# Cross-attention and FFN of eight sequences: an earlier first shift, another order within the slots, and the last scores over four banks

## What was changed

- Front: `turn_max(0, 0)` comes right after head 9 instead of head 10, its copy goes ahead of `copy_kq(3)`, and the sync queue sends the shift ahead of `x_all[:, 4:B]`, where ScalarE's queue did. Dummy matmuls are added: 16 ahead of `turn_xn1(2)`, 8 for 6 beside eight heads of slot 0, and 16 over all rows for 10 over half of them ahead of slot 0's scores.
- Slots 2 to 6: the copy of the second turned maxima stands between exponentials 2 and 3 instead of behind 3. Slots 3 to 6: the transposes of `xn2` come ahead of the first half of the down projection, which goes to `ffn_bank` and gets a copy of its own.
- Slot 0: three statistics on VectorE stand two heads later, and GpSimd fills `v_ops[5]` sooner.
- Last slot: scores run over four banks (`last_scores`), times_v of the slot before comes sooner, `gate_up` of b - 2 uses `ffn_bank` and `prep_bank`, and the down projections of b - 3, b - 2 and b - 1 all stand behind the last exponential. The rings of `tanh`, `gated` and `hidden` hold 3 instead of 2.

```diff
             sp.wait_ge(mask_ready, 1)
             spread_mask(sp, 1)
             from_dram(sp, 1, 0)
-            sp.wait_ge(max_t_ready, 1)
+            spread_shift(sp, 0, 0)
             sp.dma_start(x_all[:, 4:B], x[:, 4:B]).then_inc(x_in[3], 16)
...
+        def bank_of_last(k):
+            return (score_bank[0], score_bank[1], max_bank[0], max_bank[1])[k % 4]
...
+            def last_scores(k):
+                n = HEADS * LAST + k
+                if k < 2:
+                    pe.wait_ge(probs_ready, n - 1)
+                elif k < 4:
+                    pe.wait_ge(max_done, HEADS * B)
+                else:
+                    pe.wait_ge(probs_ready, n - 3)
+                if k % HALF == 0:
+                    pe.wait_ge(shift_spread[LAST][k // HALF], 16)
+                for t in range(TT):
+                    mm = pe.matmul(bank_of_last(k)[:, t * S:(t + 1) * S], rows(k_ops, LAST, ROWS)[:, k, t * P:(t + 1) * P],
+                                   rows(q_ops, LAST, ROWS)[:, k, :], start=True, stop=True)
+                mm.then_inc(scores_ready, 1)
...
             project_v(1, score_bank[0])
+            keep_warm(16, pv_bank)
             pe.wait_ge(v_ready, 1)
             turn_xn1(2, post_bank)
...
-                keep_warm_beside(6 if k in (0, 6, 7, 11, 12, 13, 14, 15) else 2, pv_bank)
+                keep_warm_beside(8 if k in (0, 6, 7, 11, 12, 13, 14, 15) else 2, pv_bank)
...
                 if k == 9:
                     pe.wait_ge(part1_done, 1)
                     project_kq(3)
+                    turn_max(0, 0, prep_bank)
...
-                if k == 10:
-                    turn_max(0, 0, prep_bank)
             pe.wait_ge(q_rest, 2)
             pe.wait_ge(v_ready, 4)
-            keep_warm_beside(10, pv_bank)
+            keep_warm(16, pv_bank)
...
                     turn_max_wide(b, 1, post_bank)
-                    project_down(b - 3, 0, prep_bank[:, S:2 * S])
                     turn_xn2(b - 2, prep_bank)
+                    project_down(b - 3, 0, ffn_bank)
                     pe.wait_ge(max_t_ready, 2 * b + 2)
                     turn_pv(b - 1)
...
             b = LAST
-            both(b, 0)
+            for k in range(4):
+                last_scores(k)
+            times_v(b - 1, 3, pv_bank)
             turn_xn2(b - 2, post_bank)
             pe.wait_ge(max_t_ready, 2 * b + 1)
             pe.wait_ge(down_copied, b - 3)
             turn_max(b, 1, prep_bank)
-            times_v(b - 1, 3, pv_bank)
-            both(b, 2)
+            last_scores(4)
+            last_scores(5)
             turn_pv(b - 1)
-            project_down(b - 3, 0, ffn_bank)
-            project_down(b - 3, 1, ffn_bank)
...
             turn_attn(b)
-            project_down(b - 2, 0, pv_bank)
+            project_down(b - 3, 0, pv_bank)
             project_attn(b)
-            project_down(b - 2, 1, pv_bank)
+            project_down(b - 3, 1, pv_bank)
+            pe.wait_ge(hidden_done, CH * (b - 1) + 2)
+            project_down(b - 2, 0, max_bank[0])
+            project_down(b - 2, 1, max_bank[0])
             project_down(b - 1, 0, prep_bank)
+            project_down(b - 1, 1, prep_bank)
             turn_xn2(b, post_bank)
-            project_down(b - 1, 1, prep_bank)
-            pe.wait_ge(probs_ready, HEADS * B)
             project_gate(b, 0, score_bank[0]).then_inc(gate_last, 1)
...
+            copy_max_t(0, 0, prep_bank)
             copy_kq(3)
-            copy_max_t(0, 0, prep_bank)
-            spread_shift(act, 0, 0)
...
                 exp(b, 2)
+                if b >= 2:
+                    copy_max_t(b, 1, post_bank)
                 exp(b, 3)
...
                 if b >= 3:
-                    copy_max_t(b, 1, post_bank)
                     copy_xn2_t(b - 2, prep_bank)
+                    copy_down_half(b - 3)
...
             b = LAST
             exp(b, 0)
             exp(b, 1)
+            exp(b, 2)
+            copy_pv(b - 1)
             copy_xn2_t(b - 2, post_bank)
+            exp(b, 3)
             copy_max_t(b, 1, prep_bank)
-            copy_pv(b - 1)
```

More of the change, by code:

```diff
@@ L36 @@
 PARTS_RING = 4
+GATED_RING = 3
+HIDDEN_RING = 3
 WEIGHT_SCALE = 1.0 / 127.0
@@ L113, in build @@
         attn_t = sb("attn_t", [P, S], F32)
-        tanh = sb("tanh", [P, 2, S], F32)
-        gated = sb("gated", [P, 2, S], F32)
-        hidden = sb("hidden", [P, 2, CH, S], F32)
+        tanh = sb("tanh", [P, GATED_RING, S], F32)
+        gated = sb("gated", [P, GATED_RING, S], F32)
+        hidden = sb("hidden", [P, HIDDEN_RING, CH, S], F32)
         x_in = [sem(f"x_in{i}") for i in range(4)]
@@ L167, in build @@
         max_part1, max_part2 = sem("max_part1"), sem("max_part2")
-        parts_cleared, down_copied, y_added = sem("parts_cleared"), sem("down_copied"), sem("y_added")
+        parts_cleared, down_half_done, down_half_copied = (sem(n) for n in ("parts_cleared", "down_half_done",
+                                                                            "down_half_copied"))
+        down_copied, y_added = sem("down_copied"), sem("y_added")
         block = ctx.enter_context(nc.Block())
@@ L471, in project_down @@
                 for c in range(CH):
-                    mm = pe.matmul(to[:, t * P:(t + 1) * P], hidden[:, b % 2, c, t * P:(t + 1) * P], wff[:, 2 * CH + c],
+                    mm = pe.matmul(to[:, t * P:(t + 1) * P], hidden[:, b % HIDDEN_RING, c, t * P:(t + 1) * P], wff[:, 2 * CH + c],
                                    start=c == 0, stop=c == CH - 1)
@@ L475, in project_down @@
                     mm.then_inc(down_done, 1)
+                elif b < OUTPUTS_ON_POOL:
+                    mm.then_inc(down_half_done, 1)
             def project_down_by_chunk(b, to):
@@ L480, in project_down_by_chunk @@
                     for t in range(TT):
-                        mm = pe.matmul(to[t][:, 0:P], hidden[:, b % 2, c, t * P:(t + 1) * P], wff[:, 2 * CH + c],
+                        mm = pe.matmul(to[t][:, 0:P], hidden[:, b % HIDDEN_RING, c, t * P:(t + 1) * P], wff[:, 2 * CH + c],
                                        start=c == 0, stop=c == CH - 1)
@@ L608, in _ @@
                         pe.wait_ge(part1_done, 6)
+                    if b >= 3:
+                        pe.wait_ge(down_half_copied, b - 2)
                     project_gate_up(b - 2, 0, ffn_bank)
@@ L649, in _ @@
                 if b >= 3:
-                    project_down(b - 3, 1, prep_bank[:, S:2 * S])
+                    project_down(b - 3, 1, prep_bank)
                 if b >= 2:
@@ L660, in _ @@
             turn_max(b, 1, prep_bank)
-            times_v(b - 1, 3, pv_bank)
-            both(b, 2)
+            last_scores(4)
+            last_scores(5)
             turn_pv(b - 1)
-            project_down(b - 3, 0, ffn_bank)
-            project_down(b - 3, 1, ffn_bank)
-            both(b, 4)
+            pe.wait_ge(hidden_done, CH * (b - 2))
+            project_gate_up(b - 2, 0, ffn_bank)
+            last_scores(6)
+            last_scores(7)
             turn_attn(b - 1)
-            pe.wait_ge(max_done, HEADS * B)
@@ L669, in _ @@
-            project_gate_up(b - 2, 0, max_bank[0])
-            both(b, 6)
+            times_v(b, 0, pv_bank)
             project_attn(b - 1)
[L672 to L675, removed]
+            last_scores(8)
+            last_scores(9)
+            pe.wait_ge(max_t_ready, 2 * b + 2)
+            project_gate_up(b - 2, 1, prep_bank)
+            last_scores(10)
+            last_scores(11)
@@ L676, in _ @@
+            times_v(b, 1, pv_bank)
+            pe.wait_ge(hidden_done, CH * (b - 2) + 1)
             project_gate_up(b - 2, 2, ffn_bank)
-            both(b, 10)
+            last_scores(12)
+            last_scores(13)
             turn_xn2(b - 1, post_bank)
-            times_v(b, 1, pv_bank)
-            both(b, 12)
+            pe.wait_ge(hidden_done, CH * (b - 2) + 2)
             times_v(b, 2, prep_bank)
-            both(b, 14)
+            last_scores(14)
+            last_scores(15)
@@ L683, in _ @@
             turn_pv_half(b, 0)
-            pe.wait_ge(hidden_done, CH * (b - 2) + 1)
-            project_gate_up(b - 1, 0, max_bank[0])
+            pe.wait_ge(hidden_done, CH * (b - 2) + 3)
+            project_gate_up(b - 1, 0, ffn_bank)
             times_v(b, 3, prep_bank)
-            pe.wait_ge(hidden_done, CH * (b - 2) + 2)
-            project_gate_up(b - 1, 1, max_bank[1])
+            project_gate_up(b - 1, 1, max_bank[0])
             turn_pv_half(b, 1)
-            pe.wait_ge(hidden_done, CH * (b - 2) + 3)
@@ L691, in _ @@
-            project_gate_up(b - 1, 2, ffn_bank)
+            project_gate_up(b - 1, 2, max_bank[1])
             turn_attn(b)
-            project_down(b - 2, 0, pv_bank)
+            project_down(b - 3, 0, pv_bank)
             project_attn(b)
-            project_down(b - 2, 1, pv_bank)
+            project_down(b - 3, 1, pv_bank)
+            pe.wait_ge(hidden_done, CH * (b - 1) + 2)
```

(84 more changed lines are left out.)

## What the kernel has to compute

```python
def attention(query, key, value, mask):
    Q, K, V = heads(query @ w_q.T), heads(key @ w_k.T), heads(value @ w_v.T)
    scores = jnp.einsum('bhtd,bhsd->bhts', Q, K) / np.sqrt(DK)
    scores = jnp.where(m, scores, -jnp.inf)
    attn = jax.nn.softmax(scores, axis=-1)
    return merge(jnp.einsum('bhts,bhsd->bhtd', attn, V)) @ w_o.T

x = x + attention(layernorm(x), ctx_1024, ctx_1024, mask)
y = layernorm(x)
x = x + (silu(y @ wg.T) * (y @ wu.T)) @ wd.T
```

## Baseline

| what | value |
|---|---|
| time, median of 3 runs | 170.38 us |
| profiled execution: its own time | 169.66 us |
| profiled execution: span | 167.7 us |
| PE busy | 153.7 us (92%) |
| DVE busy | 131.3 us (78%) |
| ACT busy | 113.6 us (68%) |
| POOL busy | 62.7 us (37%) |
| chain that ended last, PE | 64% |
| chain that ended last, DVE / ACT / issue | 11% / 9% / 7% |

### Its profile

The page is one execution under the profiler, slowest core; times in us unless marked ns, Lnnn a source line. Parts: engine busy times, 40 slices in busy tenths (PEclk is TensorE's granted clock), DMA queues, the critical chain, the costliest instruction groups (busy, mean ns, idle before and its releaser), DMA issues.

```text
span 167.7 us, 4268 instructions
## 1 busy us (share of the span) xinstructions
PE 153.7 (92%) x1598; PEld 97.3 (58%) x1598; DVE 131.3 (78%) x313; ACT 113.6 (68%) x248; POOL 62.7 (37%) x114
## 2 busy tenths in 40 slices
PE   5977996999989899999999999999999979999693
PEld 5765663454546456555655555555566537656592
DVE  5787996797698969997997899799979923825762
ACT  3362466498998999877778777777777666584130
POOL 8748984533672695060025005200700160100100
PEclk9999999699999999999999999999999999999999
DMA  4668968776479628925500830291000001000021
GB/s 156 206 187 236 212 129 265 203 119 186 146 152 243 179 47 157 307 67 115 81 6 0 162 66 0 37 158 33 4 2 5 32 2 64 4 0 0 0 68 31
DMA packets 17797, 17.06 MB, mean 102 GB/s; under 512 B 1584, under 2 KB 16176, under 8 KB 17104
## 3 DMA queue, kind: packets, MB, share of 16 engines
q1 hardware_dynamic: 17422, 16.50, 41.3%
q10 hardware_dynamic: 354, 0.28, 0.5%
HBM read 9.24 MB, written 7.34 MB: 99 GB/s over the span
## 4 chain that ended last, share of the span: by engine, by line
PE 64%; DVE 11%; ACT 9%; issue 7%; POOL 5%; DMA 2%; ACTq 0%; POOLq 0%
PE score_bank L322 13%; PE pv_bank L398 12%; PE ffn_bank L457 4%; PE prep_bank L472 4%; PE max_bank L342 4%; DVE neg_max L967 4%; PE ffn_bank L460 4%; ACT probs L716 3%; PE post_bank L443 2%; DMA q_ops<-max_t 2%; PE post_bank L419 2%; PE ffn_bank L356 2%; PE ffn_bank L360 2%; PE post_bank L369 1%; ACT xn L749 1%
## 5 line engine op out<-in xcount | busy, mean ns | idle before, releaser
L967 DVE TENSOR_REDUCE neg_max<-max_bank 128x2 f32<-128x512 f32 x123 | 79.1, 685 | 13.6 <-PE max_bank L342 13.4
L716 ACT ACTIVATE probs<-score_bank 128x512 f32<-128x512 f32 x128 | 69.6, 599 | 11.8 <-PE score_bank L322 11.6
L322 PE MATMUL score_bank<-q_ops,k_ops 51*128 51x256 bf16 x256 | 41.6, 274 | 3.4 <-DMA q_ops<-max_t 1.8
L342 PE MATMUL max_bank<-k_ops,q_ops 49*128 49x256 bf16 x246 | 41.4, 275 | 0.3
L322 PEld LDWEIGHTS score_bank<-q_ops,k_ops 51*128 51x128 bf16 x256 | 18.9, 94 | 24.4 <-ACT probs L716 12.4
L398 PE MATMUL pv_bank<-probs,v_ops 128*32 128x256 f32 x480 | 32.9, 392 | 0.0
L1284 POOL TENSOR_TENSOR rstd<-var,minus_half 128x2 f32<-128x2 f32 x8 | 5.7, 707 | 55.5 <-DVE var L1064 55.5
L398 PEld LDWEIGHTS pv_bank<-probs,v_ops 128*32 128x32 f32 x480 | 12.8, 110 | 11.6 <-issue 6.7
L342 PEld LDWEIGHTS max_bank<-k_ops,q_ops 49*128 49x128 bf16 x246 | 16.0, 94 | 4.9 <-DVE neg_max L967 2.9
L806 ACT ACTIVATE tanh<-ffn_bank 128x256 f32<-128x256 f32 x17 | 6.5, 383 | 8.0 <-PE ffn_bank L460 8.0
L457 PE MATMUL ffn_bank<-xn_t,wff 128*128 128x256 f32 x36 | 11.4, 398 | 0.0
(11 more groups left out here) (157 smaller groups left out, 242.9 us busy)
## 6 DMA issues: line engine op xcount, KB each, us to landing
k_ops<-k_rows SPq DMA_DIRECT2D x7, 384.0 KB, 4.5
q_ops<-q_rows SPq DMA_DIRECT2D x7, 384.0 KB, 6.1
k_rows<-kq_parts SPq DMA_DIRECT2D x8, 192.0 KB, 3.0
q_rows<-kq_parts SPq DMA_DIRECT2D x8, 192.0 KB, 2.9
k_rows<-kq_parts SPq DMA_DIRECT2D x8, 128.0 KB, 2.6
q_rows<-kq_parts SPq DMA_DIRECT2D x8, 128.0 KB, 2.5
out<-x_all SPq DMA_DIRECT2D x7, 128.0 KB, 2.0
wff_int<-w_ff SPq DMA_DIRECT2D x1, 576.0 KB, 4.3
```

What stands on the lines that cost most here:

```text
L322: mm = pe.matmul(score_bank[k % 2][:, t * S:(t + 1) * S], rows(k_ops, b, ROWS)[:, k, t * P:(t + 1) * P], rows(q_ops, b, ROWS)[:, k, :], st ...
L342: mm = pe.matmul(bank_of_max(b, k)[:, t * S:(t + 1) * S], rows(q_ops, b, MAX_ROWS)[:, k, t * P:(t + 1) * P], rows(k_ops, b, MAX_ROWS)[:, k ...
L716: act.activation(probs[:, k % RING].rearrange("p t s -> p (t s)"), score_bank[k % 2][:, :], ACT.Exp, scale=SCALE).then_inc(probs_ready, 1)
L967: dve.tensor_reduce(neg_max[:, b % 2, :, k], bank_of_max(b, k)[:, :].rearrange("p (t s) -> p t s", t=TT), AX.X, ALU.max, negate=True).then ...
```

## Expected

The prediction took TensorE to bound the kernel almost throughout. Front 1.2 and clock 1.0, loop 0.6 and last slot 1.8 sum to 4.6 us off about 170, so 165.5 us, range 163.4 to 168.4.

## Timing with the edit

Change in run time: -3.2%.

| what | before | after |
|---|---|---|
| time, median | 171.81 us (4 runs, 169.38 to 174.33) | 165.02 us (4 runs, 164.86 to 165.25) |
| profiled execution: its own time | 169.66 us | 165.25 us |
| profiled execution: span | 167.7 us | 163.4 us |
| ratio of times | 1 | 0.9678, 95% interval 0.9637 to 0.9719 |

What follows compares the result with a forecast made beforehand.

Steps and rivals of the forecast that it cites:

- The bound, TensorE: Whole kernel: TensorE bounds it almost throughout, so its idle time, low-clock time and work ahead of each exponential count.
- The first score about 1.2 us forward: Front: turning after head 9, copying sooner and sending from the sync queue bring the first score about 1.2 us forward.
- The clock term: Front, after the first shift's wait: a shorter wait with more dummies recovers 1.0 us of 1.7 us of work lost.
- The whole front: Up to the end of slot 0: 1.2 us from the sooner first score plus 1.0 us from the clock.
- its larger term: Front: the first score coming about 1.2 us forward.
- The loop: Slots 3 to 6: transposes ahead of the down projection and a sooner shift copy give 0.2 us a slot, 0.6 in all.
- The last slot: Last slot: four banks fill a 0.95 us wait, a 1.34 us down projection moves behind the last exponential; 1.8 us counted.
- the deduction for the shift's later copy: Last slot: the shift's later copy may cost some tenths of a us.
- The sum of 4.6 us: Whole kernel: 1.2 + 1.0 + 0.6 + 1.8 = 4.6 us off about 170, so 165.5 us.
- The strongest counter-case: Clock still falls after the front's wait, last slot's later second shift stalls score 8: 168.2 us; chance of within 2% 0.30.

## Afterwards

### Why the time came out near the forecast, and which steps missed

The main cause of the gain: TensorE stopped waiting, and was relieved of work, at three places where it set the end. Medians with one part of the change undone, against 165.02 us for the changed kernel: the front (all up to the end of slot 0) 167.43 us, the last slot 167.38 us, slots 2 to 6 166.51 us, so 2.4, 2.4 and 1.5 us. They add up to 6.3 us where the medians of the kernel before (170.1 to 171.8 us, by set of runs) stand 5.1 to 6.8 us above.

**The bound, TensorE, was right.** Its busy time went from 153.7 to 154.1 us while the span fell from 167.7 to 163.4 us.

**"The first score about 1.2 us forward" failed.** In the profiles it came 0.33 us later, at 27.11 instead of 26.78 us; in four more profiles of kernels with the same front it came at 26.04 to 26.81 us. The shift itself was no longer what it waited for: VectorE's last maxima of slot 0 and the added dummies were. These had become late because head 8 waited for its queries. Their read left the sync queue late and took 3.9 us to land; the read and the matmul of head 8, before and then after:

```profile
15.01 1.13 SPq L195 DMA_DIRECT2D q_ops<-q_rows  x1
19.20 0.27 PE L342 MATMUL score_bank<-k_ops,q_ops 49*128 49x256 bf16 x1
```

```profile
16.66 0.42 SPq L202 DMA_DIRECT2D q_ops<-q_rows  x1
20.64 0.27 PE L364 MATMUL score_bank<-k_ops,q_ops 49*128 49x256 bf16 x1 [0.42 <-DVE neg_max L1005]
```

The trace puts head 8's last wait down to VectorE, but that was done at 20.28 us, and the read landed at about 20.56 us, so the read is taken to have come last. Some 0.5 us of that delay came from further ahead: the first read of keys left at 10.94 instead of 10.48 us. With the added dummies taken out the queries' read left at 15.12 us, and the first score came at 25.21 us, 1.57 us forward. So the sooner shift does what the forecast said, but not beside the dummies, which the forecast took to be free. Without them the kernel took 164.42 us, 0.6 us less (163.86 to 164.94 us against 164.86 to 165.25 us). At a mean clock of 1.00 it spanned 162.1 and 162.2 us, the changed kernel 163.0 to 163.4 us.

**The clock term, 1.0 us for the sooner shift and the dummies together, was near in size; the roles were not seen.** In the profile before, TensorE idled 1.80 us for the shift and the granted clock then stood at 0.51 and 0.64 in two stretches of 2 us, the 1.2 GHz level for most of both; after, it stayed at 1.00. By the Trainium skill, page "TensorE: Matmul & The Clock Gate", section "What's actually happening", the clock has just these two levels and recent activity chooses between them; the traces agree, with stretches at 0.50 in the kernel without the added dummies and at 1.00 in the changed one. The two parts of the change stand in for each other. With the shift late but the dummies kept, the clock held and the kernel took 165.46 us; with the shift sooner and no added dummies, 164.42 us; with neither, 166.41 us; with slot 0's order undone too, 167.43 us. So the sooner shift alone is worth 2.0 us and, once the dummies are there, 0.4 us. In the kernel without the added dummies, executions at a mean clock of 0.99 spanned 163.1 us and at 1.00 162.1 and 162.2 us: the fall there cost 1 us.

**The whole front was forecast at 2.2 us and measured 2.4 us, which is in part luck**, as its larger term failed in the profiles. The two profiles alone make it 0.2 us, because the kernel before had been profiled in one of its quickest executions. At full clock that small figure fits: two executions of the kernel before at a mean clock of 1.00 spanned 167.0 and 167.8 us, 3.6 to 4.8 us above the changed kernel, and the loop and the last slot account for 3.9 us of it. So most of the front's 2.4 us seems to be earned in executions in which the clock falls or a read comes late; these are few executions, and no run tested it by itself.

**The loop was mis-sized: 0.6 us forecast, 1.5 us measured.** The term was read from a wait of 0.16 us ahead of the down projection, rounded to 0.2 us a slot. The forecast spoke of slots 3 to 6, which would be 0.8 us; the wait stands in slots 4 to 6 alone. With slots 2 to 6 undone, slots 4 to 6 each lost 0.3 us, slot 3 0.45 us, and slot 2, which was left out of the sum though its copy of the shift moves too, 0.25 us. The weight load waited twice as long as the matmul behind it, and that was the better measure; in the kernel before:

```profile
121.43 0.74 PEld L472 LDWEIGHTS prep_bank<-wff,hidden 128*128 128x128 f32 x6 [0.33 <-DVE hidden L1072]
```

**The last slot was under-sized: 1.8 us forecast, 2.4 us measured.** The wait and the matmuls that it was counted from were read rightly. TensorE's wait of 0.95 us ahead of the transposes was filled, for which the four banks were needed: with the new order on two banks the scores waited 0.47 and 0.58 us and the kernel took 166.24 us. The down projection of 1.34 us left the stretch ahead of the last exponential: put back there, it brought its 1.35 us and a wait of 0.52 us for its bank, 166.97 us in all. A third wait, 0.20 us for a copy, went as well. What failed is the deduction for the shift's later copy: no wait for it arose. Behind the last scores nothing changed (17.62 us to the end before, 17.67 us after), though three down projections stand there now instead of two: they fill the time in which VectorE and GpSimd work at the last layernorm, and end at 155.40 us, 0.3 us after VectorE has the normalised rows (155.08 us).

**The sum of 4.6 us came nearer than its parts.** The parts undone one at a time give 6.3 us, 1.7 us more. The time was still hit within 0.5 us because the changed kernel stands 5.1 us below the lowest median of the kernel before (170.1 us), and the forecast started from about 170 us. Why the parts add up to more than that is not shown; the spread of the kernel before is as large as the difference.

**The strongest counter-case**, a clock that falls again and a stalled score 8, at 168.2 us, didn't occur: the clock stayed at or above 0.998 in the mean, and score 8 did not wait.

**What stays open:** what the new order of slot 0 is worth (0 to 1 us by these medians), which of the added dummies costs the time, and why the sync queue issues more slowly beside them.

### What to carry to other kernels

Size a removed wait by the period of the loop, or by undoing it, rather than by the one row that names it: the weight load's wait and the copies that shift with it count too. Where a kernel's own runs spread by 3%, a profile of its quickest run hides what a change to its unsteady part is worth; compare the mean clock and the medians before a stretch is called cheap. Dummy matmuls that keep the clock up can become a cost once the wait that they bridged is gone (here 0.6 us by the medians), so take them out again and time both.

### What the runs showed of the hardware

In all six profiled kernels with 16 dummy matmuls more ahead of the transposes of sequence 2's normalised rows (at 12.4 us in the changed kernel), the sync queue took 1.51 to 2.28 us to issue two reads of 96 KB that leave while these run or shortly before; in the four without them it took 0.77 us. What links the two wasn't tried. One of those four stalled in the same way at the next read instead (2.11 us for one that else took 0.53 us), so the dummies are not the only occasion.

A shift of 8 KB took 3.40 to 3.65 us from issue to landing beside a load of 512 KB, in the four kernels that send it late, not far from that load's own 4.2 to 4.6 us. By the Trainium skill, page "DMA: Bandwidth & Descriptors", section "Anatomy of one DMA — SWDGE (gpsimd) path", a DMA that GpSimd issues has a fixed part of about 2.0 us that no size removes. The shift went from ScalarE's queue, so no run here tests that figure.
